# Axial attention on one core: probability blocks transposed two at a time, rows normalized ahead, V's transposes in one group

## The chip, the cores and the metric

The kernel runs on one core of a Trainium2 chip. The metric is the time of one execution on the device in microseconds (us), the median over several executions. TensorE (PE), VectorE (DVE), ScalarE (ACT), GpSimd (POOL) and SyncE (SP) each run their own instructions in order and wait for each other by semaphores. DMAs are issued by SP and by ACT.

## What is computed

```python
B, C, H, W = 8, 512, 128, 128          # D = C // 8 = 64 channels each of q, k, v
qkv = jnp.einsum('bchw,oc->bohw', x, qkv_w) + qkv_b[None, :, None, None]
q, k, v = jnp.split(qkv, 3, axis=1)
energy_h = jnp.einsum('bqhw,bkhw->bwqk', q, k)      # one 64x64 block for each column w
out_h = jnp.einsum('bwqk,bkhw->bqhw', jax.nn.softmax(energy_h, axis=-1), v)
energy_v = jnp.einsum('bqhw,bkhw->bhqk', q, k)      # one 64x64 block for each row h
out_v = jnp.einsum('bhqk,bkhw->bqhw', jax.nn.softmax(energy_v, axis=-1), v)
out = gamma * (out_h + out_v)
out = jnp.einsum('bchw,oc->bohw', out, out_w) + out_b[None, :, None, None]
return out + x
```

All data are float32. Attention runs over the 64 channels: each row and each column has a 64x64 softmax.

## The kernel before

Each of the 8 images goes through three phases, and the output projection of an image is spread over the phases of the next.

**Row phase**: 16 steps of 8 rows. PE makes q, k and v of two rows at a time (`qkv`, blocks p = 0 to 3, L396). DVE takes q and k out of PSUM with the bias (L746, into `qk_t`), ACT takes v (L601, into `v_t`). ACT also issues the loads of the next step's x into the two halves of `x1`: half 0 behind block 1, half 1 behind block 3. At the end of a step PE makes the 8 energies of the rows (L447, bank `e_ps`) and the 4 transposes that bring V in its other layout (L453, bank `vt_ps`), interleaved: energies of 4 rows, 2 transposes, energies of 4 rows, 2 transposes. DVE takes the maximum and subtracts it (L757, L760), ACT stores V (L612) and takes the exponential (L617, into `pr`). The rest of the row attention lags by one step: behind block 0 of the next step PE transposes `pr` in 4 blocks of 128x64 (`exps_t`, L407), ACT copies them into the block-diagonal `bd` (L592, `diagonal`), and behind block 1 PE applies them to V (`apply_rows`, L417, bank `ov_ps`). DVE sums the exponentials behind its block 0 (L723, L725), and `set_s` (L734) multiplies the result by the reciprocal of the sum while it writes it to S.

**Middle**: PE transposes all of Q and K to channel order, i = 0 to 7 with four banks of 4 transposes each (L509). DVE copies banks q = 0 and 2 back (L792), ACT banks 1 and 3 (L634). The last step's `exps_t` stands behind i = 0 and its `apply_rows` behind i = 1. On DVE `set_s` of that step stands behind the copies of i = 1 and ahead of those of i = 2.

**Column phase**: 8 turns of two groups (k = 0, 1) of 8 columns. A group is: energies on PE (L467), maximum, subtraction and sum on DVE (L772, L774, L780, L782), exponential on ACT (L621), normalization of `pr` on GpSimd (L324), 4 transposes on PE (`probs_t`, L475), two copies on ACT, one for either half of the partitions of `pt` (`twice`, L628), 16 small matmuls on PE (`apply_cols`, L487) and the sum into S on DVE (`add_s`, L787).

**Output projection** of image b-1 during image b: `project` (L381) is four matmuls into one PSUM bank pair, and DVE adds bias and x from `x2` (L713), after which SP stores `x2` and loads it anew. A projection waits until the addition before it has freed the bank pair. In the row phase steps go in rounds of four: the first has no projection, the other three have one behind each block p. Four more steps' projections lie in the middle and the column phase. GpSimd copies q and k of a step to `QK` (L279), keeps a copy of old rows of S (`copy_s`, L289) and makes the low parts of the projection's operand (L300). The last image is projected at the end, alone.

The order is written by hand on each engine; nothing else moves it. Loops over images, rounds and steps are loops on the chip, and the lines that hold a wait against a running count are those of the list below.

## Time and profile before

| | us |
|---|---|
| median of 3 runs | 3004.48 |
| lowest, highest run | 2992.23, 3007.21 |
| the profiled execution, whole time | 3006.85 |
| its span, first to last instruction | 3004.9 |
| PE busy in it | 2741.8 |
| DVE busy | 1453.8 |
| ACT busy | 801.7 |
| GpSimd busy | 605.6 |

The span lacks 1.95 us of the whole time. Image 0 has no projection beside it and ends at about 294 us. Images 1 to 7 take some 360 us each, until about 2836 us: 250 to 270 us of row phase, 24 of middle, 57 of columns, then a pause of 4 to 6 us of PE at the jump back. The rest is the last projection, where the DMA engines are busy all the time. How to read it: where PE has no idle time its next instruction is what the end waits for; where it idles, the releaser of the instruction behind the gap tells which chain is longer.

### The profile page before, as it was taken

How to read it: one execution, taken by the hardware profiler on the slowest of the kernel's cores; microseconds unless marked ns; L12 is line 12 of the kernel's file. 1: busy time of each engine (PE TensorE's matmuls, PEld its weight loads, DVE VectorE, ACT ScalarE, POOL GpSimd, SP SyncE). 2: the span in 40 equal slices, each digit the busy share in tenths (PEclk: the TensorE clock that was granted, in tenths of full speed). 3: DMA queues.
4: the chain of work that ended last, by engine and by line, in shares of the span. 5: the costliest groups of instructions: out<-in, count | busy, mean ns of one | idle time of the engine just before them, and what ended most of it. 6: DMA issues, size and time to landing. Idle time of an engine off the chain costs nothing.

```text
span 3004.9 us, 64111 instructions
## 1 busy us (share of the span) xinstructions
PE 2741.8 (91%) x22016; PEld 2455.5 (82%) x22016; DVE 1453.8 (48%) x2436; ACT 801.7 (27%) x1793; POOL 605.6 (20%) x737
## 2 busy tenths in 40 slices
PE   8998999999999999999999989999899989989863
PEld 8997888878888788888888878887888879889642
DVE  2226434564446543465444744448344474445763
ACT  1214212342223321233222422225222242223410
POOL 0001211221222211121221211112121222221331
PEclk9999999999999999999999999999999999999986
DMA  5540888868888688887888868887698878887899
GB/s 185 160 154 16 291 298 279 284 222 287 298 303 275 229 296 277 298 278 231 299 294 293 279 217 292 309 297 258 235 301 305 305 238 280 290 286 248 292 394 390
DMA packets 284107, 808.87 MB, mean 269 GB/s; under 512 B 20992, under 2 KB 21632, under 8 KB 283904
## 3 DMA queue, kind: packets, MB, share of 16 engines
q1 hardware_dynamic: 148736, 537.66, 49.2%
q10 hardware_dynamic: 135168, 268.45, 29.5%
q8 instruction: 133, 2.18, 0.3%
q14 instruction: 70, 0.57, 0.1%
HBM read 537.59 MB, written 268.44 MB: 268 GB/s over the span
## 4 chain that ended last, share of the span: by engine, by line
PE 41%; DMA 34%; issue 13%; DVE 5%; POOL 2%; SPq 1%; ACT 1%; POOLq 0%; DVEq 0%; ACTq 0%
PE psum L396 26%; DMA out<-x 18%; DMA x<-x 14%; PE psum L381 7%; DVE x L713 3%; PE psum L417 2%; PE psum L509 2%; DMA out<-QK 2%; POOL pr L324 1%; PE psum L407 1%; PE psum L447 1%; PE psum L453 1%; PE psum L487 1%; POOL s_hl L300 1%; SPq L212 1%
## 5 line engine op out<-in xcount | busy, mean ns | idle before, releaser
L396 PE MATMUL psum<-wqkv,x 128*128 128x192 f32 x8192 | 1453.8, 333 | 99.6 <-DMA x<-x 69.8
L396 PEld LDWEIGHTS psum<-wqkv,x 128*128 128x128 f32 x8192 | 1379.9, 195 | 138.8 <-issue 115.6
L713 DVE SCALAR_TENSOR_TENSOR x<-psum,bias_o,x 128x1024 f32<-128x1024 f32 x472 | 605.5, 1284 | 320.3 <-DMA x<-x 190.2
L746 DVE TENSOR_TENSOR qk_t<-psum,bias_qkv 128x256 f32<-128x256 f32 x512 | 217.1, 424 | 922.4 <-PE psum L396 922.4
L381 PE MATMUL psum<-s_hl,wo_hi 128*128 (+1 forms) x1024 | 471.8, 461 | 95.6 <-DVE x L713 57.1
L601 ACT ACTIVATE v_t<-psum 128x128 f32<-128x128 f32 x512 | 142.0, 277 | 1478.2 <-DVE qk_t L746 1478.1
L381 PE MATMUL psum<-s_hl,wo_lo 128*128 (+1 forms) x1024 | 414.8, 405 | 0.0
L300 POOL TENSOR_TENSOR s_hl<-S_late,s_hl (+1 forms) x182 | 232.4, 1277 | 725.1 <-ACT s_hl L581 681.2
L279 POOL COPY QK<-qk_t 128x512 f32 (+1 forms) x256 | 149.7, 615 | 914.0 <-DVE qk_t L746 914.0
L381 PEld LDWEIGHTS psum<-s_hl,wo_hi 128*128 128x128 f32 x1024 | 200.6, 196 | 160.5 <-DVE x L713 77.0
L381 PEld LDWEIGHTS psum<-s_hl,wo_lo 128*128 128x128 f32 x1024 | 201.7, 197 | 24.1
L628 ACT ACTIVATE pt<-psum 64x512 f32<-64x512 f32 x256 | 150.5, 588 | 91.2 <-PE psum L475 88.1
L300 POOL TENSOR_TENSOR s_hl<-S,s_hl x74 | 94.0, 1271 | 337.3 <-ACT s_hl L581 320.6
L487 PEld LDWEIGHTS psum<-V,pt 64*64 64x64 f32 x4096 | 131.7, 134 | 36.0 <-issue 35.5
L509 PE MATMUL psum<-ident,QK 128*128 128x128 f32 x1024 | 156.5, 310 | 1.0 <-DVE es L760 1.0
L509 PEld LDWEIGHTS psum<-ident,QK 128*128 128x128 f32 x1024 | 154.0, 257 | 2.7 <-DVE es L760 1.7
L487 PE MATMUL psum<-V,pt 64*64 64x64 f32 x4096 | 148.7, 220 | 5.4 <-ACT pt L628 3.4
L324 POOL TENSOR_TENSOR pr<-pr,rs 128x256 f32<-128x256 f32 x128 | 78.1, 613 | 374.0 <-DVE rs L782 374.0
L612 ACT ACTIVATE V<-psum,bias_v 128x512 f32 (+1 forms) x128 | 93.8, 733 | 190.8 <-PE psum L453 190.8
L417 PE MATMUL psum<-V,bd 128*128 (+1 forms) x1024 | 139.2, 278 | 0.0
L417 PEld LDWEIGHTS psum<-V,bd 128*128 128x128 f32 x1024 | 133.7, 189 | 0.0
L447 PEld LDWEIGHTS psum<-qk_t 128*64 128x64 f32 x2048 | 81.7, 138 | 63.5 <-DVE qk_t L746 35.5
(39 smaller groups left out, 1882.9 us busy)
## 6 DMA issues: line engine op xcount, KB each, us to landing
x<-x ACTq DMA_DIRECT2D x256, 1024.0 KB, 7.3
x<-x SPq DMA_DIRECT2D x472, 512.0 KB, 6.3
out<-x SPq DMA_DIRECT2D x472, 512.0 KB, 7.2
QK<-x SPq DMA_DIRECT2D x40, 512.0 KB, 5.7
out<-QK SPq DMA_DIRECT2D x40, 512.0 KB, 8.1
wqkv<-wqkv_t SPq DMA_DIRECT2D x1, 384.0 KB, 7.1
qk_t<-wo_t SPq DMA_DIRECT2D x2, 128.0 KB, 8.0
bias_qkv<-qkv_b SPq DMA_DIRECT2D x1, 64.0 KB, 7.3
```

The costliest lines, as they stand in the source:

```text
L279: nc.gpsimd.tensor_copy(QK[:, q, bass.ds(s * ROWS, ROWS), :], qk_t[:, q].rearrange("p j a d -> p (j a) d")).then_inc(qk_stored, 1)
L300: nc.gpsimd.tensor_tensor(parts[other, :], held[half, bass.ds(at * PAIRS, PAIRS), :] .rearrange("p j w -> p (j w)"), parts[half, :].bitcas ...
L381: last = nc.tensor.matmul(to[:, a, :], w[:, o * P:(o + 1) * P], s_hl[:, bass.ds(t & 1, 1), a, :], start=(k == 0), stop=(k == 1))
L396: last = nc.tensor.matmul(bank[p % 2][:, r * 3 * D:(r + 1) * 3 * D], x1[slot][:, k, at:at + W], wqkv[:, k, :], start=(k == 0), stop=(k == ...
L417: last = nc.tensor.matmul(ov_ps[:, j * W:(j + 1) * W], bd[:, j, :], V[:, bass.ds(s, 1), :, j, :].rearrange("p o w c -> p (o w) c"), start= ...
L447: last = nc.tensor.matmul(e_ps[a * D:(a + 1) * D, j * D:(j + 1) * D], qk_t[:, 0, j, a, :], qk_t[:, 1, j, a, :], start=True, stop=True)
L487: last = nc.tensor.matmul(oh_bank[k][half, w * D:(w + 1) * D], pt[k][half, w, :], V[half, :, col // 2, :, col % 2], start=True, stop=True)
L509: last = nc.tensor.transpose(ch_bank[q][:, c * P:(c + 1) * P], QK[:, ch // D, :, ch % D], ident[:])
L601: nc.scalar.activation(v_t[:, 2 * p % PAIRS:2 * p % PAIRS + 2, 2 * p // PAIRS, :], bank[p % 2][:, 0:6 * D].rearrange("p (r d) -> p r d", r ...
L628: nc.scalar.activation(pt[k][a * D:(a + 1) * D, :, :], pt_bank[k][0:D, :].rearrange("p (w d) -> p w d", w=GW), ACT.Copy)\
L713: nc.vector.scalar_tensor_tensor(out=x_in, in0=ps.rearrange("p a n -> p (a n)"), scalar=bias_o[:, o:o + 1], in1=x_in, op0=ALU.add, op1=ALU ...
L746: nc.vector.tensor_tensor(qk_t[:, :, j:j + 2, 2 * p // PAIRS, :], bank[p % 2][:, 0:6 * D].rearrange("p (r q d) -> p q r d", r=2, q=3)[:, 0:2],
```

## The change

- `exps_t` and `probs_t` transpose two 64-wide blocks of `pr` at once: 2 transposes of 128x128 in place of 4 of 128x64. Results lie on both halves of the partitions.
- So that they lie where they are needed, the 8 row energies are made in another order, and all behind the 4 transposes of V. V's second pair of transposes waits for v of block 3, with one pair ahead of it.
- In the columns ACT makes three copies for a group in place of two: one of 128x256 and two of 64x256.
- The rows of `pr` are normalized on GpSimd (`norm_rows`), as the columns are. `set_s` becomes a plain copy. `exps_t` now waits for `v_norm`.
- In a step `exps_t` moves from block 0 to block 2 and `apply_rows` from block 1 to block 3, with `diagonal` on ACT and `set_s` on DVE.
- In the middle `exps_t` moves behind i = 1 and `apply_rows` behind i = 2, and `diagonal` moves behind ACT's copies of i = 1. DVE's order there is as before.

```diff
+            def norm_rows(b, s):
+                pool.wait_ge(v_rs, b * STEPS + s + 2)
+                nc.gpsimd.tensor_tensor(pr[0][:], pr[0][:], rs[0][:].unsqueeze(2).broadcast_to([P, GPAIRS, D]),
+                                        ALU.mult).then_inc(v_norm, 1)
...
                 for u in range(ROUND):
                     s = r * ROUND + u
+                    norm_rows(b, s - 1)
                     copy_s(b, s)
...
-                pe.wait_ge(v_exp, t + 2)
+                pe.wait_ge(v_norm, t + 2)
                 pe.reg_add(bd_due, bd_due, 2)
-                for j in range(PAIRS):
-                    last = nc.tensor.transpose(pt_ps[0:D, j * P:(j + 1) * P], pr[0][:, j, :], ident[:])
+                for m in range(PAIRS // 2):
+                    last = nc.tensor.transpose(pt_ps[:, m * P:(m + 1) * P], pr[0][:, 2 * m:2 * m + 2, :], ident[:])
...
-                for j in range(GPAIRS):
-                    last = nc.tensor.transpose(pt_bank[k][0:D, j * P:(j + 1) * P], pr[k][:, j, :], ident[:])
+                for m in range(GPAIRS // 2):
+                    last = nc.tensor.transpose(pt_bank[k][:, m * P:(m + 1) * P], pr[k][:, 2 * m:2 * m + 2, :], ident[:])
...
-                    if lag and p == 0:
+                    if lag and p == 2:
                         diagonal(b, s - 1)
...
-                for a in range(2):
-                    nc.scalar.activation(pt[k][a * D:(a + 1) * D, :, :],
-                                         pt_bank[k][0:D, :].rearrange("p (w d) -> p w d", w=GW), ACT.Copy)\
-                      .then_inc(pt_ready[k], 1)
+                probs = pt_bank[k][:, 0:GPAIRS * D].rearrange("p (w d) -> p w d", d=D)
+                nc.scalar.activation(pt[k][:, 0:GPAIRS, :], probs, ACT.Copy).then_inc(pt_ready[k], 1)
+                for c in range(2):
+                    nc.scalar.activation(pt[k][(1 - c) * D:(2 - c) * D, GPAIRS:GW, :], probs[c * D:(c + 1) * D],
+                                         ACT.Copy).then_inc(pt_ready[k], 1)
...
-                dve.wait_ge(v_rs, t + 2)
                 dve.wait_ge(ov_done, t + 2)
-                nc.vector.tensor_tensor(S[:, bass.ds(s * PAIRS, PAIRS), :],
-                                        ov_ps[:].rearrange("p (j w) -> p j w", j=PAIRS),
-                                        over(rs[0], W), ALU.mult).then_inc(s_set, 1)
+                nc.vector.tensor_copy(S[:, bass.ds(s * PAIRS, PAIRS), :],
+                                      ov_ps[:].rearrange("p (j w) -> p j w", j=PAIRS)).then_inc(s_set, 1)
...
-                    if lag and p == 1:
+                    if lag and p == 3:
                         set_s(b, s - 1, kept)
```

PE in a step with projections, before, from block 0 of `qkv` (L396) on; the four rows of L381 are one projection:

```order
L396 MATMUL psum<-wqkv,x_0 128x192 x8
L405 REGISTER_ALU
L407 MATMUL psum<-ident,pr 64x128 x4
L375 ISA
L378 ISA
L381 MATMUL psum<-s_hl,wo_hi 128x512
L381 MATMUL psum<-s_hl,wo_lo 128x512
L381 MATMUL psum<-s_hl,wo_hi 128x512
L381 MATMUL psum<-s_hl,wo_lo 128x512
L396 MATMUL psum<-wqkv,x_0 128x192 x8
L417 MATMUL psum<-V,bd 128x128 x4
L378 REGISTER_ALU
```

PE in the same step now, from block 2 on (`qkv` is L412, a projection L397); ahead of it blocks 0 and 1 have only their projections between them:

```order
L412 MATMUL psum<-wqkv,x_1 128x192 x8
L421 REGISTER_ALU
L423 MATMUL psum<-ident,pr 128x128 x2
L394 REGISTER_ALU
L397 MATMUL psum<-s_hl,wo_hi 128x512
L397 MATMUL psum<-s_hl,wo_lo 128x512
L397 MATMUL psum<-s_hl,wo_hi 128x512
L397 MATMUL psum<-s_hl,wo_lo 128x512
L408 REGISTER_ALU
L412 MATMUL psum<-wqkv,x_1 128x192 x8
L433 MATMUL psum<-V,bd 128x128 x4
L394 REGISTER_ALU
```

The transposes and the application of the step before have moved from ahead of the projections of blocks 0 and 1 to ahead of those of blocks 2 and 3.

PE at the end of that step and the start of the next, before:

```order
L447 MATMUL psum<-qk_t 64x64 x4
L453 MATMUL psum<-ident,v_t 128x128 x2
L444 REGISTER_ALU
L447 MATMUL psum<-qk_t 64x64 x4
L453 MATMUL psum<-ident,v_t 128x128 x2
L391 ISA
L392 ISA
L396 MATMUL psum<-wqkv,x_0 128x192 x8
```

The same place now (V's transposes are L460, the energies L467):

```order
L459 REGISTER_ALU
L460 MATMUL psum<-ident,v_t 128x128 x2
L459 REGISTER_ALU
L460 MATMUL psum<-ident,v_t 128x128 x2
L463 ISA
L467 MATMUL psum<-qk_t 64x64 x8
L407 ISA
L412 MATMUL psum<-wqkv,x_0 128x192 x8
```

The two groups of energies have become one and moved to the end.

PE in the middle, image 0, before (L509 are the channel transposes, 16 for each i; L467 are the first energies of the columns):

```order
L509 MATMUL psum<-ident,QK 128x128 x16
L405 REGISTER_ALU
L407 MATMUL psum<-ident,pr 64x128 x4
L509 MATMUL psum<-ident,QK 128x128 x16
L417 MATMUL psum<-V,bd 128x128 x4
L509 MATMUL psum<-ident,QK 128x128 x96
L467 MATMUL psum<-QK 64x64 x16
```

The same place now (L525 are the channel transposes):

```order
L525 MATMUL psum<-ident,QK 128x128 x32
L421 REGISTER_ALU
L423 MATMUL psum<-ident,pr 128x128 x2
L525 MATMUL psum<-ident,QK 128x128 x16
L433 MATMUL psum<-V,bd 128x128 x4
L525 MATMUL psum<-ident,QK 128x128 x80
L482 MATMUL psum<-QK 64x64 x16
```

Both parts of the row attention have moved back by one i, the application from behind i = 1 to behind i = 2.

## Rows read from the trace of the kernel before

**Rows 1.** The page's part 1: busy us (share of the span) xinstructions.

```profile
PE 2741.8 (91%) x22016; PEld 2455.5 (82%) x22016; DVE 1453.8 (48%) x2436; ACT 801.7 (27%) x1793; POOL 605.6 (20%) x737
```

**Rows 2.** Waits of the span: engine line <- releaser: us, times, longest.

```profile
DVE x L713 <- DMA x<-x: 190.2, 83, 5.0
...
PE psum L396 <- DMA x<-x: 69.8, 53, 9.6
...
PE psum L381 <- DVE x L713: 57.1, 66, 4.3
```

**Rows 3.** Timeline, PE, steps 6 to 9 of image 4: start, length, instructions, [idle before].

```profile
1503.06 0.45 PE L447 MATMUL psum<-qk_t 128*64 128x64 f32 x8
...
1504.19 0.44 PE L453 MATMUL psum<-ident,v_t 128*128 128x128 f32 x2
1504.47 2.77 PE L396 MATMUL psum<-wqkv,x 128*128 128x192 f32 x16
...
1511.02 1.08 PE L417 MATMUL psum<-V,bd 128*128 x8
1513.03 0.50 PE L381 MATMUL psum<-s_hl,wo_hi 128*128 x1 [0.92 <-DVE x L713]
...
1523.38 0.80 PE L381 MATMUL psum<-s_hl,wo_hi 128*128 x1 [2.99 <-DVE x L713]
...
1529.90 0.60 PE L407 MATMUL psum<-ident,pr 128*64 128x128 f32 x4
1530.34 2.77 PE L396 MATMUL psum<-wqkv,x 128*128 128x192 f32 x16
...
1539.16 0.45 PE L447 MATMUL psum<-qk_t 128*64 128x64 f32 x8
1539.54 0.44 PE L453 MATMUL psum<-ident,v_t 128*128 128x128 f32 x2
1539.91 0.45 PE L447 MATMUL psum<-qk_t 128*64 128x64 f32 x8
...
1541.52 2.86 PE L396 MATMUL psum<-wqkv,x 128*128 128x192 f32 x16 [0.79 <-DMA x<-x]
```

**Rows 4.** Timeline of the same stretch, DVE and then ACT.

```profile
1511.69 1.28 DVE L713 SCALAR_TENSOR_TENSOR x<-psum,bias_o,x 128x1024 f32<-128x1024 f32 x1 [3.46 <-DMA x<-x]
...
1539.72 0.28 ACT L601 ACTIVATE v_t<-psum 128x128 f32<-128x128 f32 x1 [2.32 <-DVE qk_t L746]
```

**Rows 5.** Windows: span, us, busy of PE, PEld, DVE, ACT, POOL, granted clock, DMA.

```profile
1505.00:1509.00 4.00, 4.00 (x26) 3.79 (x25) 1.66 (x5) 1.82 (x5) 0.00 (x0) 1.00 0.98 261
1523.40:1526.40 3.00, 3.00 (x14) 1.95 (x14) 1.16 (x2) 0.28 (x1) 1.73 (x3) 0.50 0.73 208
```

**Rows 6.** Timeline, all engines, middle of image 4.

```profile
1671.45 1.09 PE L417 MATMUL psum<-V,bd 128*128 128x128 f32 x8
...
1672.38 4.82 PE L509 MATMUL psum<-ident,QK 128*128 128x128 f32 x32
1672.68 0.69 DVE L734 TENSOR_TENSOR S<-psum,rs 128x512 f32<-128x512 f32 x1 [0.92 <-PE psum L417]
1673.29 0.69 DVE L792 COPY QK<-psum 128x512 f32 x1
```

**Rows 7.** Timeline, PE, a turn of image 4's columns with projections.

```profile
1701.61 0.62 PE L475 MATMUL psum<-ident,pr 128*64 128x128 f32 x4
1702.17 0.69 PE L467 MATMUL psum<-QK 128*64 128x64 f32 x16
...
1708.39 0.63 PE L475 MATMUL psum<-ident,pr 128*64 128x128 f32 x4
```

**Rows 8.** Timeline, DVE, the same turn.

```profile
1706.17 0.42 DVE L772 TENSOR_REDUCE mx<-psum 128x4 f32<-128x256 f32 x1
...
1709.69 0.42 DVE L772 TENSOR_REDUCE mx<-psum 128x4 f32<-128x256 f32 x1 [0.29 <-PE psum L467]
```

**Rows 9.** Timeline, PE, two turns of image 0's columns.

```profile
280.69 0.60 PE L475 MATMUL psum<-ident,pr 128*64 128x128 f32 x4 [0.64 <-POOL pr L324]
...
285.86 0.60 PE L475 MATMUL psum<-ident,pr 128*64 128x128 f32 x4 [0.63 <-POOL pr L324]
```

**Rows 10.** Lines by form: line, engine, op, names, shapes, xcount | busy, mean ns | idle before.

```profile
L407 PEld LDWEIGHTS psum<-ident,pr 128*64 128x64 f32 x512 | 56.6, 113 | 11.0 <-issue 4.7
...
L453 PEld LDWEIGHTS psum<-ident,v_t 128*128 128x128 f32 x512 | 52.0, 143 | 17.6
```

More of the change, by code:

```diff
@@ L347, in image @@
                 else:
-                    with pool.Fori(0, STEPS) as s:
+                    copy_qk(b, 0)
+                    with pool.Fori(1, STEPS) as s:
+                        norm_rows(b, s - 1)
                         copy_qk(b, s)
+                    norm_rows(b, STEPS - 1)
                 with pool.Fori(2 * (LATE - 2) if second else 0, TURNS) as i:
@@ L440, in step @@
                     pe.wait_ge(ident_ready, 1)
[L441 to L454 removed]
+                pe.wait_ge(v_stored, t + 1)
+                for j in range(PAIRS):
+                    pe.wait_ge(v_kept, t * PAIRS + PAIRS // 2 + j // 2 + 2)
+                    last = nc.tensor.transpose(vt_ps[:, j * P:(j + 1) * P], v_t[:, j, :, :], ident[:])
+                last.then_inc(vt_done, 1)
+                pe.wait_ge(v_sub, t + 1)
+                pe.wait_ge(qk_kept, (t + 1) * PAIRS + 1)
+                for y in range(PAIRS):
+                    for x in range(2):
+                        row = qk_t[:, :, 2 * x + y // 2, y % 2, :]
+                        last = nc.tensor.matmul(e_ps[x * D:(x + 1) * D, y * D:(y + 1) * D], row[:, 0], row[:, 1],
+                                                start=True, stop=True)
+                last.then_inc(ev_done, 1)
             def round_of_steps(b, r):
@@ L589, in diagonal @@
                 act.wait_ge(pv_done, t + 2)
-                src = pt_ps[0:D, :].rearrange("p (j a d) -> p j a d", j=PAIRS, a=2)
-                for a in range(2):
-                    nc.scalar.activation(bd[a * D:(a + 1) * D, :, a * D:(a + 1) * D], src[:, :, a, :],
+                for c in range(2):
+                    half = slice(c * D, (c + 1) * D)
+                    nc.scalar.activation(bd[half, :, half].rearrange("p (a m) d -> p m a d", a=2),
+                                         pt_ps[half, 0:2 * P].rearrange("p (m a d) -> p m a d", m=2, a=2),
                                          ACT.Copy).then_inc(bd_ready, 1)
@@ L603, in step @@
                                          ACT.Copy).then_inc(v_kept, 1)
-                    if lag and p == 0:
+                    if lag and p == 2:
                         diagonal(b, s - 1)
@@ L637, in middle @@
             def middle(b, second):
-                for q in (1, 3):
-                    channels(b, 0, q)
+                for i in range(2):
+                    for q in (1, 3):
+                        channels(b, i, q)
                 diagonal(b, STEPS - 1)
@@ L750, in step @@
                         sums_rows(b, s - 1)
-                    if lag and p == 1:
+                    if lag and p == 3:
                         set_s(b, s - 1, kept)
```

41 lines of the change are left out of this document (18 added, 23 removed).

## The prediction

> **What bounds the kernel now.** I read the page's shares first: PE is busy for 91% of the span, no other engine for half of it [rows 1]. So less work on PE is worth time wherever PE doesn't wait. Then the waits [rows 2]: DVE waits 190 us for x (`x2`) to land, PE 70 us for `x1`, and PE 57 us for DVE's addition, which is the first of these seen one step on. These waits lie in the row phases of images 1 to 7, where projections run beside the steps. The row phase of image 0 has next to none.
>
> The timeline shows where in a round they fall [rows 3]. In the third step with projections, x for its first addition lands late: DVE idles 3.46 us [rows 4], and PE, with `apply_rows` (0.9 us) already behind it, idles another 0.92 us ahead of the projection of block 1. Going through the PE timeline, I count such a wait in 25 of the 28 third steps. Once in an image, at the end of its second round, there is one more ahead of block 3 (2.99 us here). After that comes the step without projections, and then PE waits for half 0 of `x1` (0.79 us here; 70 us in all, so some 2.5 us for each of the 28 rounds). Everything between these two waits is PE's own work.
>
> **Narrow transposes to wide ones.** In the step without projections four 64-wide transposes take 1530.34 - 1529.90 = 0.44 us of PE [rows 3]. Two 128-wide transposes of the same sort are there already: V's pair, 1504.47 - 1504.19 = 0.28 us up to the next `qkv`. So one `exps_t` saves 0.16 us. In the columns four take 1702.17 - 1701.61 = 0.56 us [rows 7]; two ahead of energies are V's again, 1539.91 - 1539.54 = 0.37 us [rows 3], a saving of 0.19 us, or 0.37 us in a turn.
>
> **V's transposes in one group.** The four pieces take 1504.47 - 1503.06 = 1.41 us. An energies-to-transposes piece is 0.38 us, a transposes-to-energies piece 0.37 us. One group has one change each way; with 0.16 us for each further transpose (half of 0.37, less the change) and 0.25 us for eight further energy records, I get 0.66 + 0.64 = 1.30 us, a saving of 0.11 us. The bounds are 0 and 0.2 us.
>
> The price: the second pair waits for v of block 3. In the trace ACT finishes it at 1539.72 + 0.28 = 1540.00, 0.84 us behind the end of block 3 (1539.16) [rows 3, 4]. In most steps `apply_rows` (0.93 us) now stands in between and covers that. In step 0 of an image nothing does: a pair takes 0.3 us, so PE stalls 0.6 us, in 8 steps.
>
> **Columns.** With projections a turn takes 1708.39 - 1701.61 = 6.78 us and PE idles hardly at all [rows 7]. With 0.37 us less it would take 6.41. But DVE is next: one group costs it 1709.69 - 1706.17 - 0.29 = 3.23 us [rows 8], 6.46 us for a turn, with every instruction in order. I take 0.22 us for each of these 42 turns, bounds 0 and 0.37: 9 us. The other 22 turns are bound by the chain through the group k = 1, at whose end PE waits 0.64 us for GpSimd [rows 9]; in it lies one `probs_t`, so 0.18 us each, 4 us. Three copies on ACT in place of two have about the same sum of lengths and slack behind them. Columns: **-13 us**.
>
> **Middle.** Here something is added. DVE must do `set_s` before it copies banks of i = 2, and `set_s` now waits for an `apply_rows` that stands behind i = 2. PE, at i = 3, needs bank 0 of i = 2 copied. Before, from the start of `apply_rows` to the start of `set_s` are 1672.68 - 1671.45 = 1.23 us, to the next copy 0.61 more, and that copy takes 0.69 [rows 6]; with a tenth for the semaphore 2.6 us. PE itself needs 1672.38 - 1671.45 = 0.93 us to its next transposes. So PE stalls **1.7 us** at i = 3, in every image, where it had been covered by the transposes of i = 2. Less 0.16 us: 8 x 1.54 = **+12 us**.
>
> **Row phase of image 0**: PE never waits, 15 steps x (0.16 + 0.11) = **-4 us**; step 0 of all eight images 8 x (0.6 - 0.11) = **+4 us**.
>
> **Row phases of images 1 to 7.** 105 steps x 0.27 = 28 us of PE work go. Behind a wait for DMA a saving counts only so far as it also lets the next transfer start earlier. It does in part: DMA runs dry once in a round until PE has done blocks 0 and 1 of the next step, and `exps_t` no longer stands there. I let three quarters count, bounds a third and all: **-21 us**.
>
> Against that stands what the move does to the third step. `exps_t` and `apply_rows`, 0.44 + 0.93 us, stood ahead of the projection of block 1 and were done while x was on its way. Now 0.28 + 0.93 = 1.2 us stand behind that wait. PE's idle time there grows from 0.9 to some 2.3 us, and the step ends 1.2 us later against the landing of x. The clock may add to it: ahead of 1513 the idle time is 0.92 us and the next record takes 0.50 us, behind the idle time of 2.99 us it takes 0.80, and that stretch shows a granted clock of 0.50, 1.2 GHz, against 1.00, 2.4 GHz, in a dense one [rows 3, 5]. 3 us at the lower level lose 1.5 us of work. 2.3 us lie between the two cases, so I take half, 0.8 us. In 21 of the 28 rounds the wait for `x1` (2.5 us on average) or the one ahead of block 3 comes next and covers 2.0 us. In the last round of an image the middle follows, which waits for no load: 7 x 2.0 = **+14 us**.
>
> Moves priced at nothing: `norm_rows` on GpSimd (some 0.6 us) begins when DVE has its sums, behind block 0, and is needed behind block 2, over 5 us later; GpSimd is busy for 20%. It is queued ahead of `copy_s`, the low parts and the copy of `QK`; their own inputs come later in the step. `diagonal` on ACT has a whole `qkv` block (2.6 us) before it is needed, as before.
>
> **Sum**: -4 + 4 + 12 - 13 - 21 + 14 = -8 us, against the profiled execution's 3006.85: **2999 us**. The median of the runs, 3004.48, is 2.4 us under that execution, which I leave in the range. Half a per cent, 15 us, is about what a measurement of this kernel can tell from no change, so this is within it.
>
> **A rule that speaks against the change.** One weight load of 64 columns takes 113 ns on average, one of 128 columns 143 ns [rows 10], so a wide one costs much less than two narrow ones. The Trainium skill, page TensorE: Matmul & The Clock Gate, section LDWEIGHTS (loading the stationary operand), says that the time of a load goes with its columns. By that rule two wide loads would cost as much as four narrow ones, and the saving of 0.16 us would be nothing.
>
> **Rivals.**
> 1. *The waits absorb everything the move costs.* For it: the two waits for x add up to more than the moved work. All 28 us of the row phases count, the last rounds cost nothing because x lands earlier with the faster steps, columns give 16: -4 + 4 + 12 - 16 - 28 = -32, **2975 us**.
> 2. *The work moved behind the wait isn't covered in any round.* The load of `x1` for the second step of a round is issued behind block 1 of the step without projections. If that step starts 2.0 us later, so may the load and its landing, and the wait of PE for `x1` is as long as before. Then all 28 rounds cost 2.0 us, 42 us more than in the sum: **3041 us**, slower. It decides from the point where over half of the 2.0 us reach the next round. Against it: DMA is busy throughout that stretch, so the load may land when the queue is through, whenever it was issued.
> 3. *The weight loads set the pace of transposes*, so that two wide take as long as four narrow. Then the terms are image 0 -2, step 0 +4, middle +14, columns 0, row phases 105 x 0.11 x 0.75 = -9, last rounds +14: +21, **3028 us**. Against it is V's pair with its 0.28 us. This is what the rule of the Trainium skill above would make of the time.
>
> **Chances.** The forecast 0.42, rival 1 0.34, rival 2 0.17, rival 3 0.07. The forecast is the case within 0.5% (some 2989 to 3019), rival 1 the faster one, rivals 2 and 3 the slower ones: faster 0.34, same 0.42, slower 0.24. The range runs from 2968, rival 1 with the full bound of the columns, to 3036, which takes in rival 3 and half of rival 2; less than 2 in 10 is left out.
>
> **What the profile of the changed kernel would show.** (a) A pair of transposes of `pr` takes 0.28 us up to `qkv`, 0.37 up to energies; at 0.44 rival 3 holds. (b) From V's first transpose to the next `qkv` 1.3 us, and 0.6 us idle inside it in step 0. (c) At i = 3 of the middle PE idles 1.7 us for DVE's copy. (d) PE busy falls by some 50 us and its idle time ahead of the projection of block 1 grows from 25 to over 60 us; its wait for `x1` falls from 70 to 30 us or less. If it stays at 70, rival 2 holds. (e) A turn with projections takes 6.5 to 6.6 us with no idle time of DVE. (f) PE never waits for `norm_rows` in a step; if it does, I have missed the chain that sets the end.

## The result and the profile after

| | before | after |
|---|---|---|
| median of 4 runs each, us | 3000.61 | 2951.51 |
| lowest, highest run | 2992.23, 3007.21 | 2947.86, 2955.76 |
| span of the profiled execution | 3004.9 | 2948.0 |

The ratio is 0.9838, with a 95% interval of 0.9807 to 0.9870: faster by 1.6%, outside the range of 2968 to 3036. Run again beside the kernel before in three more calls, the changed kernel had 2953.68, 2959.08 and 2967.55 us, with ratios of 0.9880, 0.9881 and 0.9896. So the gain is real and lies between 1.0 and 1.6%. The later ratios would give 2968 to 2973 us against 3004.48, just inside the low end of the range, so part of the miss is the luck of the first call; the terms behind the forecast were wrong either way, as shown below. Medians of one kernel differ by 16 us between calls; below, kernels are compared within a call wherever that is possible. (A call is one round of measurements of several kernels on one chip.)

The page's part 1 of the changed kernel, against [rows 1]:

```profile
PE 2646.6 (90%) x21504; PEld 2407.2 (82%) x21504; DVE 1453.6 (49%) x2436; ACT 807.8 (27%) x1921; POOL 683.0 (23%) x865
```

PE has 95 us less work. Its idle time grows from 3004.9 - 2741.8 = 263 us to 2948.0 - 2646.6 = 301 us, which takes 38 of them back and leaves the 57 us between the spans. The waits (engine, line, releaser: us, times, longest), against [rows 2]:

```profile
DVE x L732 <- DMA x<-x: 120.7, 65, 4.2
...
PE psum L412 <- DMA x<-x: 66.2, 51, 9.7
```

DVE's wait for `x2` fell from 190 to 121 us, and PE's wait for `x1` hardly moved, from 70 to 66. Cut at PE's first instruction of each phase (the last projection from the end of the columns on), the two spans differ like this:

| phase, us | before | after | difference | in the sum of the prediction |
|---|---|---|---|---|
| row phase, image 0 | 217.6 | 207.8 | -9.8 | -4, and 0.5 of step 0 |
| row phases, images 1 to 7 | 1959.9 | 1915.0 | -44.9 | -21 + 14 + 3.5 = -3.5 |
| middles, 8 | 184.3 | 195.8 | +11.5 | +12 |
| columns, 8 | 465.0 | 453.8 | -11.2 | -13 |
| last projection | 168.6 | 165.9 | -2.7 | 0 |

The middles and the columns came out as forecast. The miss is in the row phases. Some of the 44.9 us is scatter, though: the trace of cols_only below has the same row code as the kernel before, and its row phases of images 1 to 7 take 1944.3 us and not 1959.9. The four traces of the changed kernel have 1915.0, 1908.5, 1924.9 and 1932.7 us there.

**Image 0**, where PE never waits. The PE timeline of one step of the changed kernel (start, length, instructions):

```profile
122.98 0.38 PE L423 MATMUL psum<-ident,pr 128*128 128x128 f32 x2
123.20 2.77 PE L412 MATMUL psum<-wqkv,x 128*128 128x192 f32 x16
...
126.74 0.60 PE L460 MATMUL psum<-ident,v_t 128*128 128x128 f32 x4
127.26 0.69 PE L467 MATMUL psum<-qk_t 128*64 128x64 f32 x16
128.00 6.17 PE L412 MATMUL psum<-wqkv,x 128*128 128x192 f32 x37
```

The wide pair takes 123.20 - 122.98 = 0.22 us, where four narrow ones took 0.44 [rows 3]. V's group takes 127.26 - 126.74 = 0.52 us here, 0.53 in the median of all steps. The energies take 0.74 us here and 0.62 in the median of the steps with no wait behind them. That is 1.14 us together against 1.41. And before, the last pair of V's transposes was followed by a bubble, a short idle time of PE:

```profile
132.23 0.44 PE L453 MATMUL psum<-ident,v_t 128*128 128x128 f32 x2
132.81 2.76 PE L396 MATMUL psum<-wqkv,x 128*128 128x192 f32 x16
```

Here are 0.58 us for a pair that takes 0.28 elsewhere. The median step of image 0 fell from 13.52 to 12.81 us. That is 0.22 + 0.27 + some 0.25 us of this bubble = 0.74, against 0.71 measured. What makes the bubble was not looked into.

**Step 0 and middle.** The stalls that the group and the move make are there, each in all eight images (PE timeline, image 4):

```profile
1366.16 0.44 PE L460 MATMUL psum<-ident,v_t 128*128 128x128 f32 x2 [0.61 <-ACT v_t L618]
...
1631.52 1.09 PE L433 MATMUL psum<-V,bd 128*128 128x128 f32 x8
1634.06 2.61 PE L525 MATMUL psum<-ident,QK 128*128 128x128 f32 x16 [1.45 <-DVE QK L809]
```

And DVE there, against [rows 6]:

```profile
1632.71 0.69 DVE L752 COPY S<-psum 128x512 f32<-128x512 f32 x1 [3.46 <-PE psum L433]
1633.32 1.28 DVE L809 COPY QK<-psum 128x512 f32 x2
```

`set_s` starts 1.19 us behind `apply_rows`, its copy takes 0.61 us to the next, and PE waits for that one: 1.45 us, 8 times.

**Columns.** A turn with projections, PE and then DVE, against [rows 7, 8]:

```profile
1660.79 0.44 PE L490 MATMUL psum<-ident,pr 128*128 128x128 f32 x2
1661.16 0.69 PE L482 MATMUL psum<-QK 128*64 128x64 f32 x16
...
1667.38 0.44 PE L490 MATMUL psum<-ident,pr 128*128 128x128 f32 x2
```

```profile
1661.89 0.42 DVE L789 TENSOR_REDUCE mx<-psum 128x4 f32<-128x256 f32 x1
...
1665.13 0.42 DVE L789 TENSOR_REDUCE mx<-psum 128x4 f32<-128x256 f32 x1
```

Two transposes take 0.37 us in place of 0.56. The turn is 1667.38 - 1660.79 = 6.59 us, and DVE's two groups start 3.24 us apart without idle time: DVE is next, as forecast. PE's idle time between energies and a projection grew from 7 to 21 us over the columns.

### The profile page after: what moved, and what is told of

The parts are those of the page before. It is cut to its first block, busy times and chain, and to the rows that moved or that the text cites. A ratio compares the mean times of both kernels' runs of the same rounds, so it can differ in the third digit from the quotient of the medians.

```text
span 2948.0 us, 63296 instructions
## 1 busy us (share of the span) xinstructions
PE 2646.6 (90%) x21504; PEld 2407.2 (82%) x21504; DVE 1453.6 (49%) x2436; ACT 807.8 (27%) x1921; POOL 683.0 (23%) x865
## 4 chain that ended last, share of the span: by engine, by line
PE 44%; DMA 30%; issue 13%; DVE 6%; POOL 2%; ACT 1%; SPq 1%; POOLq 0%; ACTq 0%; DVEq 0%
PE psum L412 29%; DMA out<-x 15%; DMA x<-x 13%; PE psum L397 8%; DVE x L732 3%; PE psum L433 2%; DMA out<-QK 2%; POOL pr L332 1%; PE psum L525 1%; PE psum L467 1%; POOL s_hl L307 1%; PE psum L503 1%; PE psum L460 1%; PE psum L423 1%; ACT s_hl L597 1%
## 5 line engine op out<-in xcount | busy, mean ns | idle before, releaser
L412 PE MATMUL psum<-wqkv,x 128*128 128x192 f32 x8192 | 1459.7, 334 | 96.9 <-DMA x<-x 66.2
L412 PEld LDWEIGHTS psum<-wqkv,x 128*128 128x128 f32 x8192 | 1380.2, 195 | 142.4 <-issue 99.7
L397 PE MATMUL psum<-s_hl,wo_hi 128*128 (+1 forms) x1024 | 469.3, 458 | 121.0 <-DVE x L732 83.1
L397 PE MATMUL psum<-s_hl,wo_lo 128*128 (+1 forms) x1024 | 413.7, 404 | 0.0
L397 PEld LDWEIGHTS psum<-s_hl,wo_hi 128*128 128x128 f32 x1024 | 199.2, 195 | 188.3 <-DVE x L732 103.6
L286 POOL TENSOR_TENSOR pr<-pr,rs 128x256 f32<-128x256 f32 x128 | 78.5, 613 | 650.6 <-DVE rs L744 650.6
L397 PEld LDWEIGHTS psum<-s_hl,wo_lo 128*128 128x128 f32 x1024 | 199.9, 195 | 24.1
L525 PE MATMUL psum<-ident,QK 128*128 128x128 f32 x1024 | 157.8, 311 | 11.5 <-DVE QK L809 11.5
L525 PEld LDWEIGHTS psum<-ident,QK 128*128 128x128 f32 x1024 | 154.0, 258 | 14.9 <-DVE QK L809 13.1
L332 POOL TENSOR_TENSOR pr<-pr,rs 128x256 f32<-128x256 f32 x128 | 78.1, 613 | 376.9 <-DVE rs L799 376.9
L307 POOL TENSOR_TENSOR s_hl<-S,s_hl (+1 forms) x74 | 94.1, 1271 | 259.3 <-ACT s_hl L597 242.5
L752 DVE COPY S<-psum 128x512 f32 (+1 forms) x128 | 88.5, 692 | 106.1 <-PE psum L433 106.1
```

Source lines behind the costliest of these rows:

```text
L307: nc.gpsimd.tensor_tensor(parts[other, :], held[half, bass.ds(at * PAIRS, PAIRS), :] .rearrange("p j w -> p (j w)"), parts[half, :].bitcas ...
L332: nc.gpsimd.tensor_tensor(pr[k][:], pr[k][:], rs[k][:].unsqueeze(2).broadcast_to([P, GPAIRS, D]), ALU.mult).then_inc(h_norm, 1)
L397: last = nc.tensor.matmul(to[:, a, :], w[:, o * P:(o + 1) * P], s_hl[:, bass.ds(t & 1, 1), a, :], start=(k == 0), stop=(k == 1))
L412: last = nc.tensor.matmul(bank[p % 2][:, r * 3 * D:(r + 1) * 3 * D], x1[slot][:, k, at:at + W], wqkv[:, k, :], start=(k == 0), stop=(k == ...
L525: last = nc.tensor.transpose(ch_bank[q][:, c * P:(c + 1) * P], QK[:, ch // D, :, ch % D], ident[:])
```

## Experiments

Medians, with the ratio to the kernel before of the same call and its 95% interval. The kernels after_again, after_third and after_fourth are the changed kernel itself. "Before" is 2992.13 us in call A, 2990.79 in B, 2997.56 in C, 2989.44 in D, 2995.96 in E.

| kernel | call | us | ratio |
|---|---|---|---|
| move_only | A | 2988.14 | 0.9979 (0.9958 to 1.0001) |
| group_only | A | 3001.69 | 1.0031 (1.0006 to 1.0056) |
| cols_only | A | 2985.86 | 0.9975 (0.9951 to 0.9998) |
| mid_mended | A | 2943.83 | 0.9847 (0.9815 to 0.9880) |
| after_again | B | 2953.68 | 0.9880 (0.9848 to 0.9913) |
| interleaved | B | 2960.03 | 0.9897 (0.9861 to 0.9934) |
| after_p12 | B | 3095.40 | 1.0370 (1.0322 to 1.0418) |
| mended_both | B | 2937.28 | 0.9828 (0.9790 to 0.9865) |
| after_p13 | C | 2965.43 | 0.9893 (0.9859 to 0.9927) |
| narrow_rows | C | 2996.15 | 0.9984 (0.9962 to 1.0006) |
| no_cols | C | 2973.35 | 0.9924 (0.9895 to 0.9953) |
| move_group | C | 3001.47 | 1.0005 (0.9977 to 1.0034) |
| after_third | D | 2959.08 | 0.9881 (0.9845 to 0.9918) |
| narrow_rows_2 | D | 2993.57 | 1.0003 (0.9977 to 1.0030) |
| wide_twice | D | 2992.21 | 1.0008 (0.9986 to 1.0029) |
| after_fourth | E | 2967.55 | 0.9896 (0.9863 to 0.9930) |
| v_plus2 | E | 2950.28 | 0.9847 (0.9817 to 0.9876) |
| v_plus4 | E | 2968.94 | 0.9908 (0.9872 to 0.9945) |

Mean length of a step of images 1 to 7 in the traces, from the end of ACT's copy of v of block 3, where half 1 of `x1` is requested, to the same place one step on. u is the place in a round of four (u = 0 has no projection, and is counted in rounds 1 to 3 only):

| us | u = 0 | u = 1 | u = 2 | u = 3 |
|---|---|---|---|---|
| before | 14.86 | 18.71 | 17.61 | 18.83 |
| move_only | 15.22 | 16.78 | 18.04 | 19.20 |
| after (first result) | 14.33 | 17.51 | 17.03 | 19.23 |
| after_third | 14.40 | 17.37 | 17.22 | 19.53 |
| after_fourth | 14.83 | 16.94 | 17.57 | 19.57 |
| narrow_rows_2 | 15.00 | 16.86 | 18.40 | 19.37 |
| wide_twice | 15.14 | 16.76 | 18.09 | 19.68 |
| after_p12 | 16.44 | 16.83 | 20.94 | 19.17 |
| v_plus4 | 14.55 | 16.88 | 17.46 | 19.03 |

### The parts alone

**move_only**: the kernel before, with the places of the changed one in the steps; the middle is untouched.

```diff
-                    if lag and p == 0:
+                    if lag and p == 2:
                         exps_t(b, s - 1)
-                    if lag and p == 1:
+                    if lag and p == 3:
                         apply_rows(b, s - 1)
```

> The kernel before with nothing changed but the places in a step: the narrow transposes behind block 2 in place of block 0, the application to V, ACT's copies of the probabilities and the write of S behind blocks 2 and 3 to match. PE's work is the same. Theory A (the gain is PE work that went, and the places don't matter): 3000 us within 8 us, PE busy as before, 2742 us. Theory B (the gain comes from the places, since loads of x start earlier in a step): 2980 us or less. My prediction's own term (work moved behind the wait for x in the third step of a round, uncovered in the last round of an image): 3015 us, and 3040 or more if no round covers it. In the profile PE's idle time ahead of the projections of blocks 1 and 3 should go from 39 us in all to over 60 in each of these cases.

Measured: 4 us faster, an interval that just touches no change. By the prediction's own term it should have cost 14 us. The waits:

```profile
DVE x L713 <- DMA x<-x: 100.3, 51, 4.7
...
PE psum L396 <- DMA x<-x: 66.9, 55, 9.4
```

DVE's wait for `x2` fell from 190 to 100 us with the move alone. The step u = 1 is 1.93 us shorter, and the other three are 0.36 to 0.43 us longer, nearly the 0.44 us that `exps_t` takes.

PE's own waits in the row phases of images 1 to 7 only changed places. Ahead of the projection of block 1 in the step u = 3 they grew from 25.2 to 43.6 us, and for half 1 of `x1` from 13 to 38 us. In return the one for half 0 in the step u = 1 fell from 42.6 to 18.9 us, and the one ahead of block 3's projection went away (13.4 us). Together they are 128 us in either kernel. In the last step of the seven images, where the prediction saw its 14 us, PE idles 10.3 us in all in place of 2.8. The bubble of image 0 is gone as well:

```profile
130.44 0.44 PE L453 MATMUL psum<-ident,v_t 128*128 128x128 f32 x2
130.72 7.97 PE L396 MATMUL psum<-wqkv,x 128*128 128x192 f32 x48
```

**group_only**: the kernel before, with V's four transposes ahead of the energies.

```diff
+                for j in range(PAIRS):
+                    pe.wait_ge(v_kept, t * PAIRS + PAIRS // 2 + j // 2 + 2)
+                    last = nc.tensor.transpose(vt_ps[:, j * P:(j + 1) * P], v_t[:, j, :, :], ident[:])
+                last.then_inc(vt_done, 1)
```

> The kernel before with only the end of a step changed: four transposes of V, then all eight energies. Theory A: a group takes 1.14 us of PE in place of 1.41, as in the changed kernel, in 128 steps, 34 us less work; but the second pair of transposes waits some 0.6 us for v of the last block in each of the 44 steps that have no projection, 26 us, because the application to V doesn't stand in between here. So 2992 us within 8 us. If the idle time inside the group is not there, 2970 us. If the group saves only the 0.11 us of my prediction: 3010 us.

Measured: 0.3% slower. Without `apply_rows` in front, V's second pair waits for v of block 3 in many steps (waits):

```profile
PE psum L444 <- ACT v_t L599: 26.8, 44, 0.6
```

These 27 us are most of the 34 us (128 x 0.27) that the group saves. Where the other 17 us went (7 us of saving left, and 10 us slower) is open.

**move_group**: both edits together. Now `apply_rows` covers that wait in all but step 0.

> The kernel before with the new places in the step and V's transposes in one group, but narrow transposes, normalization on DVE and columns as before; the middle as before too, without its new stall. PE's work should be 34 us less than before. Additive from the two runs that made one of these edits alone: -4 us (places) and +11 us (group, of which 26 us is the wait for v, which the application to V covers now): 2992 - 4 + 11 - 22 = 2977 us. If DMA takes up all savings in images 1 to 7: 2992 - 8 = 2984 us.

Measured: no change, where both theories had a gain (2977 or 2984 us), though PE is busy for 28 us less than before. PE's wait for `x1`, from the waits of this kernel:

```profile
PE psum L396 <- DMA x<-x: 94.3, 62, 9.5
```

It is 27 us longer than in move_only. Most of what the group saves at the end of a step is waited for again at the next load. The clock takes some too: PE's busy time falls by 12 us from move_only (2725.3) to move_group (2713.4) and not by 34, at a mean granted clock of 0.972 and 0.963.

**cols_only**: the kernel before with the columns' wide transposes, the three copies and the new order in `pt`. **no_cols**: the changed kernel without them.

```diff
-                for j in range(GPAIRS):
-                    last = nc.tensor.transpose(pt_bank[k][0:D, j * P:(j + 1) * P], pr[k][:, j, :], ident[:])
+                for m in range(GPAIRS // 2):
+                    last = nc.tensor.transpose(pt_bank[k][:, m * P:(m + 1) * P], pr[k][:, 2 * m:2 * m + 2, :], ident[:])
```

> The kernel before with only the columns changed: two wide transposes of the probabilities, three copies on ACT. Theory A: the column phases lose 11 us as in the changed kernel (465 to 454 us in all eight images), bound by DVE from there on, so 2989 us within 5 us. If the columns' share of the gain was owed to something else: within 3 us of 3000.

> The changed kernel with the columns as before: four narrow transposes and two copies on ACT. The column phases should be 9 to 13 us longer again, as in the run of the columns alone: 2962 to 2967 us. If the columns gave nothing at the end: 2953 us.

Measured: cols_only is 6 us faster than the kernel before, and its column phases take 452.9 us against 465.0. In no_cols they take 463.1. In the phase itself the columns are worth 12.1 and 9.3 us. no_cols has a ratio of 0.9924, some 10 us over the changed kernel's repeats (0.9880 to 0.9896), by its time somewhat more than the 2962 to 2967 us expected.

### The stalls that the change adds

**mid_mended**: on DVE, `set_s` goes behind the copies of i = 2. **mended_both**: that, and in step 0 the energies stand between V's two pairs.

```diff
+                for q in (0, 2):
+                    channels(b, 2, q)
                 set_s(b, STEPS - 1, b * KEPT if second else None)
...
-                    with dve.Fori(i0 - 1, i0 + 1) as i:
+                    with dve.Fori(max(i0 - 1, 3), i0 + 1) as i:
...
+                v_turned((0, 1))
+                if lag:
+                    v_turned((2, 3))
+                    row_energies()
+                else:
+                    row_energies()
+                    v_turned((2, 3))
```

> The changed kernel, but DVE copies both of its banks of i = 2 in the middle before it writes S for the last step. If the stall of PE at i = 3 (1.45 us in each of 8 images, 11.5 us in all) is what the moved application costs there: 2940 us, 11 us less than the changed kernel, and that idle time gone. If the chain through DVE only moves the stall to i = 4: 2951 us.

> The changed kernel with two mends: DVE copies its banks of i = 2 in the middle before it writes S, and in step 0 of an image the energies stand between the two pairs of V's transposes. Theory A: 11.5 us of PE's stall in the middle go and 2 to 3 of the 5 us in step 0, so 2937 us, a ratio of 0.995 to the changed kernel. If these stalls are made good elsewhere (by x landing at the same time as before), less than 5 us: 2947 us or more.

Measured: mid_mended has 2943.83 us, with no changed kernel in its call; its ratio of 0.9847 is below the 0.9880 to 0.9896 of the repeats, and its middles take 181.0 us in place of 195.8. The middles of mended_both take 181.1 us, and it is 16 us faster than after_again in the same call, give or take 11. That agrees with the waits of PE that went: all of the 11.5 us in the middle, and 4.9 us for v in step 0, where a wait of 2.5 us for `qk_t` came in their place. It beats both kernels. Its PE timeline has no wait behind `apply_rows`:

```profile
1628.95 1.09 PE L433 MATMUL psum<-V,bd 128*128 128x128 f32 x8
1629.88 2.49 PE L537 MATMUL psum<-ident,QK 128*128 128x128 f32 x16
```

### Where the row phases gain

**interleaved**: the changed kernel with two of V's transposes, half the energies, two transposes, half the energies. **narrow_rows**: the changed kernel with four narrow transposes in `exps_t`, and ScalarE's copy fitted to them.

```diff
-                for m in range(PAIRS // 2):
-                    last = nc.tensor.transpose(pt_ps[:, m * P:(m + 1) * P], pr[0][:, 2 * m:2 * m + 2, :], ident[:])
+                for y in range(PAIRS):
+                    last = nc.tensor.transpose(pt_ps[0:D, y * P:(y + 1) * P], pr[0][:, y, :], ident[:])
```

> The changed kernel itself, as the base for the three others of this call, which are compared with it on the same chip. Every theory: a ratio of 0.984 to the kernel before, as in the first result; 0.981 to 0.987.

> The changed kernel with V's transposes and the energies interleaved again at the end of a step (two transposes, energies of half, two transposes, energies of half), all else as changed. PE's work should grow by 0.27 us in 128 steps, 34 us. It tells how much of a saving in the row phases reaches the end: if all of it, 2951 + 30 to 34 = about 2983 us; if three quarters in images 1 to 7 as in my prediction, 2977 us; if a third, 2965 us. If the group isn't worth 0.27 us but the 0.11 us of my prediction: 2963 us and PE busy up by 14 us only.

> The changed kernel with four narrow transposes of the probabilities in the row phases again, in the same places, and ACT's copies fitted to that; columns as changed. PE's work grows by 0.22 us in 128 steps, 28 us. If a saving in the row phases reaches the end in full: 2980 us. If DMA takes it up there, as the interleaved variant showed (28 us more of PE's work, 6 us more time): 3 us for image 0 and up to 5 for the others, 2955 to 2962 us.

Measured: PE is busy for 28 us more in interleaved, which has 6 us more than after_again, give or take 10, and so can't be told from no cost. narrow_rows has 28 us more work (128 x 0.22) and takes nearly the whole gain away. That was dearer than either theory said, so it was run again beside the changed kernel. The changed kernel's own repeats had ratios of 0.988 to 0.990, at or above the top of what was expected of them. **wide_twice** has the same work without the narrow form:

```diff
-                for m in range(PAIRS // 2):
+                for m in (0, 1, 0, 1):
                     last = nc.tensor.transpose(pt_ps[:, m * P:(m + 1) * P], pr[0][:, 2 * m:2 * m + 2, :], ident[:])
```

> The changed kernel again, so that the next two are compared with it on one chip. All theories: 2946 to 2956 us, ratio 0.984 to 0.988.

> The changed kernel with the four narrow transposes of the kernel before in the rows (28 us more of TensorE work), once more. If the loss of 44 us seen between two calls is real: 2990 to 3000 us. If most of it was the difference of the calls: 2960 to 2978.

> The changed kernel with each of the two wide transposes of a step made twice: the same 0.22 us of TensorE work per step (28 us in all) as the four narrow ones, but with the wide ones' shape and ScalarE's copies as in the changed kernel. Theory W (only the time on TensorE counts, in front of the landings of x1): the same time as the narrow form, 2990 to 3000 us if that repeats. Theory N (something of the narrow form itself, its copies on ScalarE or its half-filled columns, costs beyond its time on TensorE): 2955 to 2980 us, under the narrow form by 15 us or more.

Measured: 34 and 33 us over after_third, give or take 7 or 8. The PE timelines of narrow_rows_2 and wide_twice in image 0:

```profile
124.47 0.60 PE L423 MATMUL psum<-ident,pr 128*64 128x128 f32 x4
124.90 2.77 PE L412 MATMUL psum<-wqkv,x 128*128 128x192 f32 x16
```

```profile
124.40 0.60 PE L423 MATMUL psum<-ident,pr 128*128 128x128 f32 x4
124.84 2.77 PE L412 MATMUL psum<-wqkv,x 128*128 128x192 f32 x16
```

Four take 0.43 or 0.44 us whether they are 64 or 128 wide. The two kernels differ by 1 us, give or take 6, so neither the narrow form nor its copies show a cost of their own. 28 us of work behind block 2 cost at least about their whole length.

Why not the work of V's group, then? The PE timeline of the changed kernel in image 4 shows where PE waits for `x1`:

```profile
1501.87 1.09 PE L433 MATMUL psum<-V,bd 128*128 x8
...
1505.25 2.86 PE L412 MATMUL psum<-wqkv,x 128*128 128x192 f32 x16 [1.24 <-DMA x<-x]
...
1529.87 2.86 PE L412 MATMUL psum<-wqkv,x 128*128 128x192 f32 x16 [0.82 <-DMA x<-x]
1532.57 0.38 PE L423 MATMUL psum<-ident,pr 128*128 128x128 f32 x2
```

Behind `apply_rows` come V's group and the energies, which end the step. The first wait is for half 0 ahead of block 0 of the next step, the second for half 1 ahead of block 2 of the step after that, with `exps_t` right behind this block. Half 1 is requested behind block 3 of one step and used in block 2 of the next. For u = 2 it lands 9.6 us behind its request on average in this trace, and in the kernels here PE starts block 2 only 0.1 to 0.4 us behind the landing, on average over the 28 rounds. `apply_rows`, V's group and the energies run inside that window, while PE could not use the load anyway. `exps_t`, behind block 2, runs outside it.

Half 0 has such a window too, from its request behind block 1 to block 0 of the next step. The end of a step lies in both windows, `exps_t` behind block 2 only in that of half 0. PE's waits in the row phases bear this out: from after_third to wide_twice the wait for half 0 in the steps u = 1 falls from 38 to 25 us, and the waits for half 1 rise from 25 to 48. The load of half 1 for u = 2 also lands later there, 10.3 us behind its request (10.5 in narrow_rows_2), against 9.6 to 10.1 in the four traces of the changed kernel. Why it does is open.

**v_plus2** and **v_plus4** test this with pure extra work at the end of the step:

```diff
-                for j in range(PAIRS):
+                for j in (0, 1, 0, 1, 2, 3):
                     pe.wait_ge(v_kept, t * PAIRS + PAIRS // 2 + j // 2 + 2)
```

v_plus4 has (0, 1, 0, 1, 0, 1, 2, 3).

> The changed kernel again, the measure for the next two on one chip. All theories: 2946 to 2960 us.

> The changed kernel with the first two of V's four transposes made twice: about 0.2 us more TensorE work per step, as much as wide_twice adds behind block 2 (it cost 33 us there), but at the end of the step, between the request for half 1 of x1 and its use. Theory L (work there runs while the load is on its way, so it costs little wherever TensorE then waits for the load): over the changed kernel by 15 us or less. Theory C (work on TensorE costs its length and a little more wherever it stands): over it by 22 to 32 us.

> The same with the first two made three times, about 0.4 us more per step (some 50 us in all). Theory L: over the changed kernel by 10 to 30 us, with a part that the waits don't cover. Theory C: over it by 45 to 60 us.

Measured: 17 us under and 1 us over after_fourth, each give or take some 12; after_fourth is also the slowest of the changed kernel's medians. The group takes 0.53, 0.75 and 0.97 us in the median, so v_plus4 has 0.44 us of extra work in each of 128 steps, 56 us, and that costs nothing that can be told from the scatter of after_fourth. By the ratios of all repeats it costs 4 to 8 us. The waits of after_fourth and of v_plus4:

```profile
PE psum L412 <- DMA x<-x: 79.7, 51, 9.6
```

```profile
PE psum L412 <- DMA x<-x: 51.0, 47, 9.6
```

29 us of the extra work went into PE's wait for `x1`. The clock gave back much of the rest. The page's first lines of after_fourth and v_plus4, and the mean granted clock of each:

```profile
PE 2654.9 (89%) x21504; PEld 2414.0 (81%) x21504; DVE 1454.3 (49%) x2436; ACT 808.0 (27%) x1921; POOL 682.8 (23%) x865
core 0: 2967.2 us, clock 0.967
```

```profile
PE 2689.7 (91%) x22016; PEld 2451.2 (83%) x22016; DVE 1460.8 (49%) x2436; ACT 808.9 (27%) x1921; POOL 684.5 (23%) x865
core 0: 2954.3 us, clock 0.973
```

PE is busy for 35 us more and not 56. The granted clock is 1.0 or 0.5 in every stretch, 2.4 or 1.2 GHz, so these means are 197 and 160 us at the lower level, and in the row phases 72 and 31 us. 37 us less at half speed give back some 18 us of work, as an estimate from these figures. All five runs of v_plus4 and all four of v_plus2 had a clock of 0.971 to 0.977, the four of after_fourth 0.965 to 0.969. So extra work at the end of a step comes with less idle time and with a higher clock. How much of the result is owed to the window alone was not separated; no run holds the clock fixed. wide_twice had no such help: 0.968 in the mean of its runs, as after_third.

In image 0, which has no wait for `x1`, the same work counts in full: its median step grew from 12.81 to 13.24 us. The theory that work costs its length wherever it stands has fallen.

### The places of exps_t and apply_rows

**after_p12** has `exps_t` behind block 1 and `apply_rows` behind block 2, **after_p13** has them behind blocks 1 and 3; the neighbours on ScalarE and VectorE move along.

```diff
-                    if lag and p == 2:
+                    if lag and p == 1:
                         exps_t(b, s - 1)
-                    if lag and p == 3:
+                    if lag and p == 2:
                         apply_rows(b, s - 1)
```

> The changed kernel with the row attention of the step before one block earlier: transposes of the probabilities behind block 1, application behind block 2, ACT's copy and the write of S to match. PE's work is the same. Theory A (what counts is PE's own work and what covers its waits): the application no longer stands between block 3 and V's transposes, so PE waits 0.6 us for v in the 36 further steps without projections, +20 us at most, 2965 to 2972 us, and the idle time inside V's group goes from 5 to 25 us. Theory B (the later the row attention stands, the earlier x is loaded, and that is the gain): images 1 to 7 lose more than these 0.6 us per step, 2975 us or more. If GpSimd's normalization is not ready behind block 1, PE waits for it there; at 2.6 us from its inputs I expect it just in time.

> The changed kernel with only the transposes of the probabilities (and ACT's copy of them) a block earlier, behind block 1; the application to V stays behind block 3. It tells apart what made the variant with both a block earlier 142 us slower than the changed kernel. Theory C: what counts is how much of PE's work stands between the request for half 1 of x (issued behind block 3) and its use ahead of the next block 2. In that variant the application (0.93 us) had left this stretch, and the load takes 10 to 12 us to land for the third step of a round, so that PE waited for it, 121 us in all. Here the application is back in it: within 10 us of the changed kernel, 2945 to 2965 us. Theory D: the transposes behind block 1 are the cause (they wait for GpSimd's normalization, or ACT's copy delays the request for half 0 of x): 3030 us or more.

Measured: after_p12 is 142 us over after_again. `apply_rows` (0.93 us) is out of the window, V's second pair has lost its cover, and the waits show it:

```profile
PE psum L412 <- DMA x<-x: 178.5, 79, 9.5
...
PE psum L460 <- ACT v_t L618: 26.8, 44, 0.6
```

PE's wait for `x1` is 178 us in place of 66 to 80. Most of it is for half 1, now in three of the four steps of a round (40, 84 and 38 us for u = 0, 2 and 3), and its load for u = 2 lands 11.7 us behind its request. The mean granted clock is 0.953, against 0.969 in after_again. 0.93 us in each of 105 steps and the 27 us for v would make 125 us of the 142. Theory A is out, and Theory B had no more than a lower bound, 2975 us. Two groups moved by one block cost more than everything else here gained. after_p13 keeps `apply_rows` in its place, and its ratio of 0.9893 lies among the four of the changed kernel. By the window of half 1 alone it should have gained some 25 us, since `exps_t` is then inside; it didn't. A likely reason, argued from the order and not tested: ACT's `diagonal`, which waits for `exps_t`, then stands ahead of ACT's request for half 0, so `exps_t` has left the window of half 0 as it entered that of half 1.

## Why the prediction was wrong

**Right**: the stall at i = 3 (1.7 us forecast, 1.45 measured; +12 us, and +11.5). The stall in step 0 (0.6 us forecast, 0.61 measured, 8 times). DVE as the next bound of the columns (6.5 to 6.6 us a turn, 6.59 measured; -13 us, and -11.2). `norm_rows` on GpSimd: no wait of PE for it shows in the steps. Wide pair against four narrow: rival 3 fell, as either sort of transpose comes every 0.11 us. The rule that the time of a weight load goes with its columns (the Trainium skill, TensorE: Matmul & The Clock Gate, section LDWEIGHTS (loading the stationary operand)) doesn't show in this pace. Nor do the recorded loads double with the columns: 113 ns for 64 [rows 10] and 142 ns for 128.

**Wrong, the savings per step.** I took 0.28 us for a wide pair, from V's pair ahead of `qkv` [rows 3]; it is 0.22. In V's group I charged 0.16 us for each further transpose; four take 0.53 us, and an extra one in v_plus4 takes 0.11. So a step saves 0.22 + 0.27 = 0.49 us of work where the sum had 0.16 + 0.11 = 0.27, and PE's busy time fell by 95 us, of which 128 x (0.22 + 0.27 + 0.20) = 88 are these (0.20 us for a group of the columns). In image 0 the bubble behind V's transposes, which I had overlooked, came on top: -9.8 us in place of -3.5.

**Wrong, the term of -21 us for the row phases of images 1 to 7.** Three quarters of the saving, for all of it alike, was the wrong shape. The wide transposes count in full (wide_twice, 33 us for 28), V's group for little or nothing (interleaved, 6 us give or take 10; move_group, none). The trace had -44.9 us for these phases where the sum had -3.5 in all, with some 15 us of scatter between traces of the same row code.

**Wrong, the term of +14 us for the last rounds.** It rested on this step: `exps_t` and `apply_rows` leave the cover of the wait for x, and the wait grows by their length. move_only does exactly this in the steps, and is 4 us faster. The wait ahead of the projection of block 1 did grow, from 25.2 to 43.6 us in all, and PE's idle time in the last steps by 7.5 us, half of the 14. The step that failed is that nothing would get shorter in return: the wait for half 0 of `x1` fell by 24 us and the one ahead of block 3's projection by 13, and DVE's wait for `x2` from 190 to 100 us. Why these waits fell was not tried by itself.

**Sign (d) misled.** PE's wait for `x1` stayed near 70 us, which was to mean rival 2, 3041 us. The kernel was faster all the same. A sum of waits says how much slack a load leaves, not how long the round is: move_only and the changed kernel have 67 and 66 us of it, and their times are some 1% apart. PE's idle time ahead of the projection of block 1 grew from 25.2 to 51.4 us, not to over 60, and the 13.4 us ahead of block 3's went away. Rival 1 had the right sign and the nearest time, 2975 us. Of the move it was nearly right, as move_only shows: the waits took up what the move costs. But its saving of 28 us for the row phases had the same wrong parts as the forecast's, 0.16 and 0.11 us a step where 0.22 and 0.27 were measured and V's part hardly reached the end.

Parts don't add up here. The move alone gives -4 us, the columns -6, the group +10, and without the wide transposes of the rows all of it together, with the 16 us of stalls that the change adds, gives nothing (narrow_rows, 0.9984 and 1.0003). The wide transposes of the rows carry most of the gain. Whether they would have gained as much at their old places was not tried, nor was the normalization on GpSimd by itself.

## What to carry to other kernels

Where an engine waits for loads in a regular round, mark for each load the stretch between its request and its use. In this kernel work inside all of these stretches cost little or nothing, and work outside one of them its whole length. The same 0.2 us cost 33 us in one place and nothing that could be measured in another. So price an edit by its place, not by a share of its length, and prefer to shorten what stands outside. Then read the granted clock: a kernel with less idle time can get part of its added work back from it. And take the duration of a small group from rows of the same kind behind each other, not from a group's last piece, which has the change to the next operation in it.

## What was not expected of the hardware

- Transposes of float32 follow each other every 0.11 us whether the block that is loaded as the weight has 64 or 128 columns (0.43 and 0.44 us for four in front of `qkv`).
- A change between transposes and small matmuls costs PE time: four pieces, 1.41 us together, became two, 1.14 us together, with the same instructions.
- The same load of `x1` (half 1 for the step u = 2) lands 9.6 to 10.1 us behind its request in the four traces of the changed kernel, 10.4 us in the kernel before and 11.7 us in after_p12. The kernels issue the same loads; changed and after_p12 differ only in the places of the row attention.
- The granted clock went with the order of work: 0.965 to 0.969 in the runs of after_fourth, 0.971 to 0.977 with 56 us more of transposes at the ends of the steps (v_plus4).
